# A sign network on two float32r parts instead of three bf16 parts

### Which function is being tuned?

```python
# third block (B = 4, L = 512, D = 512, hidden 2048)
up_w, down_w = sign(up_weight), sign(down_weight)
hidden = relu(einsum('bsd,hd->bsh', x, up_w) * up_scale)
out = einsum('bsh,dh->bsd', hidden, down_w) * down_scale
x = layernorm(x + out * output_scale)

# weights of the sixth block (w1, w2, w3, 512 x 1408 values or the reverse)
scale = 1.0 / clip(mean(abs(w)), 1e-05, None)
wq = clip(round(w * scale), -1.0, 1.0)
```

### What was edited?

Signs are stored as f32 and read as float32r. x and h are each split into a high float32r part and a low one, and TensorE multiplies both. ScalarE applies ReLU twice to each PSUM tile: once into the high part, once into f32 h; VectorE subtracts. One f32 buffer holds one ternary weight at a time, and each weight is loaded, summed, averaged and rounded within batch 0, 1 or 2; ScalarE's bf16 copy stands ahead of the next batch's ReLUs. Half of the up signs are loaded when the stage begins, and no longer ahead of it. The buffers of this stage are allocated at fixed places in the arena, which grows from 53000 to 53208 words.

```diff
-        for i in range(3):   # pe_up, pe_down: parts
+        for i in range(2):
...
-                ins = e.matmul(ps, s.up[:, k, m * P:(m + 1) * P], s.xp[i][:, k, :], start=(k == i == 0), stop=(k == C - 1 and i == 2))
+                ins = e.matmul(ps, s.up[m // 4][:, k, m % 4 * P:(m % 4 + 1) * P], s.xp[i][:, k, :], start=(k == i == 0), stop=(k == C - 1 and i == 1))
...
-                ins = e.matmul(ps, s.hp[i][:, m, t * P:(t + 1) * P], s.down[:, m, :], start=(m == i == 0), stop=(m == s.FC - 1 and i == 2))
+                ins = e.matmul(ps, s.hp[i][:, m, t * P:(t + 1) * P], s.down[:, m, :], start=(m == i == 0), stop=(m == s.FC - 1 and i == 1))
...
     # act_all
+                if m == 0 and b:
+                    s.act_weight(act, b - 1)
                 act.e.wait_ge(*R.at_filled(act, ("up", b, m)))
+                if m == 0 and b:
+                    act.e.wait_ge(*R.at_filled(act, ("y", b - 1, T - 1)))
+                e.activation(s.hp[0][:, m, :], R.bank(("up", b, m)), ACT.Relu, scale=s.us[:, m:m + 1]).then_inc(*act.up("sign_h_high"))
                 if s.FC * b + m >= 2:
                     act.e.wait_ge(*act.on("sign_h_parts", 0, s.FC * b + m - 1))
                 e.activation(s.h[:, m % 2, :], R.bank(("up", b, m)), ACT.Relu, scale=s.us[:, m:m + 1]).then_inc(*R.empty(act, ("up", b, m)))
-            if b:
-                s.act_weight(act, b - 1)
...
     # dve_x
-        e.tensor_copy(parts[0], ps).then_inc(*dve.up_step("sign"))
+        e.tensor_copy(high, ps).then_inc(*dve.up_step("sign"))
         dve.e.wait_ge(*dve.at_step("sign"))
-        e.tensor_tensor(rest, ps, parts[0], ALU.subtract).then_inc(*R.empty(dve, ("xT", b, t)))
-        dve.e.wait_ge(*R.at_emptied(dve, ("xT", b, t)))
-        e.tensor_copy(parts[1], rest).then_inc(*dve.up_step("sign"))
-        dve.e.wait_ge(*dve.at_step("sign"))
-        e.tensor_tensor(parts[2], rest, parts[1], ALU.subtract).then_inc(*dve.up("sign_x_parts"))
+        e.tensor_tensor(low, ps, high.bitcast(F32), ALU.subtract).then_inc(*R.empty(dve, ("xT", b, t)))
...
     # dve_h
-        dve_split3(dve, "sign", s.h[:, m % 2, :], s.hr[:, m % 2, :], [p[:, m, :] for p in s.hp]).then_inc(*dve.up("sign_h_parts"))
+        dve.e.wait_ge(*dve.on("sign_h_high", 0, s.FC * b + m + 1))
+        dve.e.tensor_tensor(s.hp[1][:, m, :], s.h[:, m % 2, :], s.hp[0][:, m, :].bitcast(F32), ALU.subtract).then_inc(*dve.up("sign_h_parts"))
...
     # dve_all, after the splits of the next x
+            if b < 3:
+                s.dve_sum(dve, b)
+            s.dve_y(dve, b, 1)
+            s.dve_y(dve, b, 2)
+            if b < 3:
+                s.dve_mean(dve, b)
+                s.dve_weight(dve, b)
+            s.dve_y(dve, b, 3)
...
-        s.w = carve(3, s.WF)
+        s.w, s.wq = carve(s.WF), carve(s.WF, dt=BF16)
...
-HALVES = ("d_parts", "d_signs", "d_w")
+HALVES = ("d_parts", "d_w")
```

More of the change, by code:

```diff
@@ L14 @@
 BF16 = mybir.dt.bfloat16
+F32R = mybir.dt.float32r
 ALU = mybir.AluOpType
@@ L25 @@
 ROUND = 1.5 * 2 ** 23
+WORDS = 53208
 class Signals:
@@ L159, with __init__ @@
 class Arena:
-    def __init__(self, tensor, start=0):
-        self.t, self.at = tensor, start
+    def __init__(self, tensor, start=0, place=None):
+        self.t, self.at, self.place = tensor, start, place
     def __call__(self, *shape, dt=F32):
         n = int(np.prod(shape))
-        words = n if dt == F32 else (n + 1) // 2
-        v = self.t[:, self.at:self.at + words]
+        words = (n + 1) // 2 if dt == BF16 else n
+        if self.place is not None:
+            self.at = -(-self.at // 8) * 8
+        if self.place is None:
+            v = self.t[:, self.at:self.at + words]
+        else:
+            v = self.place(self.at, words, F32R if dt == F32R else F32)[:, :]
         self.at += words
         assert self.at <= self.t.shape[1], self.at
-        if dt != F32:
+        if dt == BF16:
             v = v.bitcast(dt)
@@ L247 @@
 class Norm:
-    AT = 52960
+    AT = 53136
     def __init__(self, stage, carve):
@@ L253, in __init__ @@
         assert carve.at <= self.AT, carve.at
-        carve = Arena(carve.t, self.AT)
+        carve = Arena(carve.t, self.AT, carve.place)
         self.stats = carve(T, 6)
@@ L329 @@
 class Stage:
-    pool_works, unrolled, ONCE, EARLY, START = False, False, (), (), 0
+    pool_works, unrolled, ONCE, EARLY, START, PLACED = False, False, (), (), 0, False
     def turns(self, name):
@@ L414, in __init__ @@
         s.gate, s.og = carve(2, T, W), carve(T, W)
-        s.raw, s.sg = carve(512), carve(512, dt=BF16)
+        s.raw, s.sg = carve(512), carve(512)
         s.norm = Norm("delta", carve)
@@ L1699, in pe_all @@
             s.pe_turned(pe, B - 1, t)
[L1705 to L1714, removed]
 class SignFFN(Stage):
-    name, pool_works, unrolled = "sign", True, True
+    name, pool_works, unrolled, PLACED = "sign", True, True, True
     F = 2048
@@ L1727 @@
     WF = C * 1408
-    ONCE = ("sign_weights", "sign_late", "sign_up0", "sign_up1", "sign_down", "sign_out_scale", "sign_w_loaded0", "sign_w_loaded1", "sign_w_loaded2",
+    ONCE = ("sign_weights", "sign_late", "sign_up0", "sign_up1", "sign_up2", "sign_down", "sign_out_scale", "sign_w_loaded",
             "sign_ones", "sign_sums", "sign_means", "sign_rounded", "sign_quantised", "sign_w_stored", "sign_deq_stored", "sign_x0", "sign_x1", "sign_x2", "sign_x3")
     EARLY = ("sign_weights", "sign_x0", "sign_up0", "sign_up1")
-    RING = ("sign_filled", "sign_emptied_by_act", "sign_emptied_by_dve", "sign_dve_step", "sign_h_parts", "sign_x_parts", "sign_scaled", "sign_summed")
+    RING = ("sign_filled", "sign_emptied_by_act", "sign_emptied_by_dve", "sign_dve_step", "sign_h_high", "sign_h_parts", "sign_scaled", "sign_summed")
     def __init__(self, io, carve, ps, x_in, x_out):
@@ L1736, in __init__ @@
         s.early_from = carve.at
-        s.up = carve(C, s.F, dt=BF16)
+        first = carve(2, C, 512, dt=F32R)
         s.us, s.ident = carve(s.FC), carve(P)
@@ L1741, in __init__ @@
         assert carve.at <= X_AT
-        s.w = carve(3, s.WF)
+        dead_from = carve.at
+        s.w, s.wq = carve(s.WF), carve(s.WF, dt=BF16)
+        s.dead = (dead_from, carve.at)
         assert X_AT + 2 * T * D <= carve.at
-        s.dead = (carve.at - 3 * s.WF, carve.at - s.WF)
-        s.down = carve(s.FC, D, dt=BF16)
+        second = carve(2, C, 512, dt=F32R)
+        s.up = [first[:, 0], first[:, 1], second[:, 0], second[:, 1]]
+        s.down = carve(s.FC, D, dt=F32R)
         s.ds, s.os, s.ones = carve(D), carve(1), carve(P)
[L1747 to L1751, removed]
+        s.xp = [carve(C, L, dt=F32R) for _ in range(2)]
+        s.h, s.ys = carve(2, L), carve(2, L)
+        s.hp = [carve(s.FC, L, dt=F32R) for _ in range(2)]
         s.wsum, s.wmean, s.winv, s.wdeq = carve(4), carve(4), carve(4), carve(4)
@@ L1765, in plan, with sp_up @@
                 yield from ((("xT", b + 1, t), "dve") for t in range(T))
-            if b == 1:
-                yield ("total",), "dve"
-            yield from ((("y", b, t), "dve") for t in range(1, T))
+            yield ("y", b, 1), "dve"
+            yield ("y", b, 2), "dve"
+            if b < 3:
+                yield ("total", b), "dve"
+            yield ("y", b, 3), "dve"
+    def sp_up(self, sp, signal, q):
+        signs = self.io["d_signs"][:, :16, :].rearrange("p (c q) n -> p c q n", c=C)
+        sp.e.dma_start(self.up[q].bitcast(F32), signs[:, :, q]).then_inc(*sp.up(signal, 16))
     def sp_early(self, sp):
@@ L1774, in sp_early @@
         sp.e.dma_start(s.ident, io["c_masks"][:, 0, :]).then_inc(*sp.up(w, 16))
-        signs = io["d_signs"][:, :16, :].rearrange("p (c q) n -> p c q n", c=C)
-        up = s.up.rearrange("p c (q n) -> p c q n", n=512)
-        sp.e.dma_start(up[:, :, 0], signs[:, :, 0]).then_inc(*sp.up("sign_up0", 16))
+        s.sp_up(sp, "sign_up0", 0)
         sp.e.dma_start(s.us, io["C_us"]).then_inc(*sp.up(w, 16))
-        for q in range(1, 4):
-            sp.e.dma_start(up[:, :, q], signs[:, :, q]).then_inc(*sp.up("sign_up1", 16))
+        s.sp_up(sp, "sign_up1", 1)
     def sp_before(self, sp):
         s, io = self, self.io
-        sp.e.dma_start(s.down, io["d_signs"][:, 16:, :]).then_inc(*sp.up("sign_down", 16))
+        s.sp_up(sp, "sign_up2", 2)
+        s.sp_up(sp, "sign_up2", 3)
+        sp.e.dma_start(s.down.bitcast(F32), io["d_signs"][:, 16:, :]).then_inc(*sp.up("sign_down", 16))
         sp.e.dma_start(s.ds, io["C_ds"].partition_broadcast(P)).then_inc(*sp.up("sign_late", 16))
@@ L1787, in sp_before, with sp_load_weight @@
         s.sp_x(sp, 1)
-        for i, n in enumerate(("F_w1T", "F_w2T", "F_w3T")):
-            sp.e.dma_start(s.w[:, i].rearrange("p (c n) -> p c n", n=io[n].shape[1]), io[n].rearrange("(c p) n -> p c n", p=P)).then_inc(*sp.up(f"sign_w_loaded{i}", 16))
+        s.sp_load_weight(sp, 0)
+    def sp_load_weight(self, sp, i):
+        s, io, n = self, self.io, ("F_w1T", "F_w2T", "F_w3T")[i]
+        if i:
```

(91 more changed lines are left out.)

### Where does the old version spend its time?

One profiled execution on the slowest core, in us unless ns is written; L12 is line 12 of the kernel. 1 busy time (PEld: TensorE's weight loads), 2 busy tenths in 40 slices (PEclk: granted clock), 3 DMA queues, 4 the chain that ended last, 5 costly groups with the idle time before them and its releaser, 6 DMA issues.

```text
span 3399.3 us, 51800 instructions
## 1 busy us (share of the span) xinstructions
PE 2793.4 (82%) x20614; PEld 1403.9 (41%) x20662; DVE 2075.0 (61%) x3282; ACT 1400.1 (41%) x2513; POOL 1180.5 (35%) x1118
## 2 busy tenths in 40 slices
PE   5888888876777675599998989898868989899777
PEld 3665656543223232244443545444433333333243
DVE  3333232322898989887763565656646757576577
ACT  3333323322555454211114545454524646465555
POOL 0443333331766665400005343525233524242000
PEclk7888898878888888899998999999888999899999
DMA  2212121221221223121125242423336535352301
GB/s 84 70 48 66 45 69 40 62 54 44 106 100 45 87 76 99 64 92 42 42 83 155 89 120 84 120 83 107 131 71 117 102 69 116 67 111 62 115 25 38
DMA packets 209376, 271.73 MB, mean 80 GB/s; under 512 B 84640, under 2 KB 117824, under 8 KB 208240
## 3 DMA queue, kind: packets, MB, share of 16 engines
q1 hardware_dynamic: 209136, 268.42, 28.1%
HBM read 187.89 MB, written 54.92 MB: 71 GB/s over the span
## 4 chain that ended last, share of the span: by engine, by line
PE 40%; DVE 9%; issue 5%; ACT 4%; POOL 2%; DMA 1%; SPq 0%; ACTq 0%; DVEq 0%; POOLq 0%
PE ps L229 7%; PE ps L1846 5%; PE ps L1857 5%; PE ps L3363 4%; PE ps L3350 4%; PE ps L3336 3%; PE ps L3295 2%; PE ps L3327 2%; PE ps L2507 1%; PE ps L2515 1%; ACT arena L3441 1%; DVE arena L1427 1%; PE ps L2565 1%; DMA arena<-arena 1%; DVE arena L2770 1%
## 5 line engine op out<-in xcount | busy, mean ns | idle before, releaser
L229 PE MATMUL ps<-arena 128*128 128x512 f32 (+3 forms) x1280 | 470.4, 519 | 18.6 <-ACT arena L2607 6.1
L3540 DVE TENSOR_REDUCE arena<-ps 128x1 f32<-128x512 f32 x512 | 330.5, 686 | 222.8 <-PE ps L3336 221.3
L3441 ACT ACTIVATE arena<-ps 128x512 f32<-128x512 f32 x512 | 287.8, 597 | 276.6 <-PE ps L3350 273.0
L1459 POOL TENSOR_TENSOR arena<-arena 128x1024 f32<-128x1024 f32 x128 | 311.2, 2432 | 192.7 <-DVE arena L1451 192.7
L1475 PE MATMUL ps<-arena 128*128 128x512 f32 x512 | 267.3, 662 | 55.7 <-POOL arena L1459 55.5
L1451 DVE TENSOR_TENSOR_SCAN arena<-ps,arena 128x1024 f32<-128x1024 f32 x128 | 291.4, 2277 | 32.9 <-ACT ps L1442 32.9
L229 PEld LDWEIGHTS ps<-arena 128*128 128x128 f32 (+2 forms) x1296 | 192.3, 154 | 250.4 <-issue 170.8
L569 POOL TENSOR_TENSOR arena<-arena 128x31 f32<-128x31 f32 (+15 forms) x217 | 130.4, 601 | 323.9 <-DMA arena<-d_a 307.4
L1442 ACT ACTIVATE ps<-arena 128x511 f32<-128x511 f32 x256 | 165.1, 679 | 188.3 <-DVE arena L1451 188.1
L3350 PE MATMUL ps<-arena 99*128 99x512 bf16 x512 | 198.1, 390 | 43.6 <-ACT arena L3441 33.4
L3336 PE MATMUL ps<-arena 96*128 96x512 bf16 x512 | 201.2, 395 | 19.0 <-issue 15.3
(11 more groups left out here) (349 smaller groups left out, 5385.2 us busy)
## 6 DMA issues: line engine op xcount, KB each, us to landing
arena<-d_bc SPq DMA_DIRECT2D x32, 1024.0 KB, 5.6
arena<-d_x SPq DMA_DIRECT2D x28, 1024.0 KB, 6.8
arena<-d_parts SPq DMA_DIRECT2D x192, 128.0 KB, 4.7
d_x<-arena SPq DMA_DIRECT2D x80, 256.0 KB, 2.5
arena<-arena SPq DMA_DIRECT2D x128, 128.0 KB, 2.1
arena<-in_D_wlm SPq DMA_DIRECT2D x12, 1024.0 KB, 6.2
d_parts<-arena SPq DMA_DIRECT2D x32, 384.0 KB, 2.5
arena<-arena SPq DMA_DIRECT2D x16, 512.0 KB, 8.4
```

What stands on the lines that cost most here:

```text
L229: ins = pe.e.matmul(ps[:m, :n], lhsT(k), rhs(k), start=(k == 0), stop=(k == chunks - 1))
L1459: pool.e.tensor_tensor(h, h, s.bc[:, turn % s.SLOTS, 1], ALU.mult).then_inc(*pool.up("scan_hC"))
L3441: act.e.activation(s.E[:, k % 2, j], s.rexp.bank((u, i)), ACT.Exp).then_inc(*s.rexp.empty(act, (u, i)))
L3540: dve.e.tensor_reduce(s.mx[:, u % 2, t, h:h + 1], s.rmax.bank((u, m)), AX.X, ALU.max, negate=True).then_inc(*s.rmax.empty(dve, (u, m)))
```

### What were the times without the change?

| | before |
|---|---|
| time, median of 3 runs | 3408.48 us (3404.88 to 3414.64) |
| span of the profiled execution | 3399.3 us, granted clock 0.906 |
| TensorE busy over the span | 2793.4 us (82%) |
| VectorE busy | 2075.0 us (61%) |
| ScalarE busy | 1400.1 us (41%) |
| up products, line 1846 | 1439.0 to 1736.1 us of the span |
| down products, line 1857 | 1482.1 to 1777.6 us of the span |

### Faster or slower?

Faster: a run takes 2.7% less time than it did.

The changed kernel takes 3314.47 us (median of 4 runs, 3311.85 to 3316.54) against 3406.68 us for the kernel before (4 runs, 3398.22 to 3414.64). The ratio is 0.9729 with a 95% interval of 0.9706 to 0.9753: faster, by 92 us. The forecast was 3305 us, with 3286 to 3338 as its range.

A forecast was written before the change was run, and what follows sets the result against it. TensorE was taken to bound the sign stage; 3408 - 107 (products) - 4 (ahead of the first product) + 8 (held-up down products, stores, loads, placement) = 3305 us, 8 times in 10 between 3286 and 3338.

The forecast's parts named there:

- Float32r makes one pass: Sign stage products on TensorE: each float32r product takes one pass at bf16's spacing, 1,024 products in 226 us, 107 us less.
- The feared case of two passes: Rival, sign stage: each float32r product makes two passes, 445 us against 333, kernel about 3515 us; any slower result given 0.10.
- The spacing of a float32r product: Sign stage on TensorE: float32r products spaced like bf16 ones, 0.221 us each, 226 us for 1,024.
- A weight load that doesn't hide: Sign stage, case between the two: float32r weight load not hidden behind its shorter stream eats most of the gain; no own chance.
- Can ScalarE and VectorE follow: Sign stage: both stay below TensorE's 57 us a batch, but may hold up down products about 2 us a batch, 6 in all.
- Ahead of the first product: Before the sign stage's first product: two of four VectorE operations on each of four x tiles go, about 4 us less.
- Doubled sign stores: First stage: doubled sign stores, together with larger loads and a placement change, cost perhaps 2 us.

### Why was the prediction right, and which term was mis-sized?

**Main cause.** The kernel gains 92 us because TensorE, which bounds the sign stage before and after, makes 1,024 float32r products at 0.2334 us where it made 1,536 bf16 products at 0.2158 us: 239.0 us against 331.5 us, 92.5 us less. The trace has the stretch from the first to the last run of products 91.3 us shorter. With a third float32r product put back and all else of the change kept, the kernel took 3437.45 us, 123 us more, and was slower than before by 0.6% to 1.2%.

**Float32r makes one pass: right.** It was inferred from plain f32 leaving two records of twice the stream, and from two parts replacing three. The trace has one record a product, 394 ns long against 378 ns for bf16, and a spacing of 0.2334 us. The feared case of two passes, 0.435 us a product and 3515 us in all, did not come.

**The spacing of a float32r product: this term was mis-sized.** The prediction took bf16's, read as 0.221 us, and so 226 us for all products and 107 us saved. Two things were off. The bf16 spacing came from busy time over records, some of which are missing; in unbroken runs it is 0.2158 us. For back-to-back products at the higher of TensorE's two clocks the Trainium skill (TensorE: Matmul & The Clock Gate, section "Wait — 56ns, not 53.3ns?") has N / 2.4 GHz + about 2.5 ns from start to start, measured as 215.7 ns for 512 columns. By that rule, the trace agrees for bf16, with 215.8 ns at a granted clock of 1.00. And float32r is 8% wider, 0.2334 us. The saving in products is 92.5 us, 14 us less than forecast. That the forecast as a whole missed by only 9.5 us is in part luck: two other terms, below, missed the other way by 7 us together.

**A weight load that doesn't hide: ruled out as the main reason.** The prediction named it as a risk between the two outcomes. The load did grow, from 97 ns to 188 ns. The Trainium skill (TensorE: Matmul & The Clock Gate, section "Weight-path perf modes — Fast Weight Load (FWL) and DoubleRow") says that the fast load is on for 128 weights of a type other than FP32; these two loads fit that if float32r counts as FP32, though no run here shows which mode is in use. With 64 weight columns in most float32r products the load took 135 ns and the spacing only fell to 0.2317 us, while with 256 moving columns in most of them the spacing halved to about 0.118 us under the full load of 188 ns. So most of the added cost follows the streamed columns: as a fixed cost of each product it would have given about 0.1255 us there (an estimate, half of 0.2158 us and 17.6 ns). What on that side causes it was not tried.

**Can ScalarE and VectorE follow: right, and better than forecast.** The prediction set 6 us for down products held up by ScalarE's second activation and VectorE's late weight work. The chain of the stage shows none: between the first product and the last, TensorE waits for nobody. In the up stretch of one batch, 31 us long, ScalarE is busy 22.27 us and VectorE 17.72 us. The prediction took VectorE's four operations on a tile of h as 2.8 us; two of them are casts of 0.43 us, so they took 2.24 us, and the one that is left takes 0.69 us: 1.55 us less a tile, and not 2. VectorE fits all the same. The lighter split was needed: when only the third bf16 product was dropped from the kernel before, it took 3337.00 us, 71 us less instead of the 111 us of the count (512 x 0.2158 = 110.5). At the down products TensorE waited 25.7 us for VectorE's old split, and the granted clock was 0.77 on average in one stretch with waits.

**Ahead of the first product: right.** From the first transpose to the first product there were 14.5 us and are 9.4 us: 5.1 us less, against about 4 us forecast for the two dropped operations on each x tile. With half of the up signs loaded later, TensorE did not wait for signs: its first product starts 0.1 us after VectorE has made the last low part of x.

**Doubled sign stores, put at perhaps 2 us together with larger loads and the new placement: no cost seen where they are.** A store of 256 KB lands in 2.1 us, against 1.7 us for 128 KB, but the last sign tile of the first block is made at 692.5 us of the span, against 692.9 us before.

**What the sum leaves open.** The stage itself shrank by 91.3 + 5.1 = 96.4 us, the profiled span by 84.5 us. It began 2 us later. As much is there by 25 us of the span: 32 small products at the start of the first block take 7.01 us in place of 4.98 us, and the next line's first product starts at 24.2 us against 22.1 us. It starts at 23.7 to 24.1 us in the three variations of the changed kernel and at 21.1 us with only the third bf16 product dropped, so this small delay goes with the change in all six kernels profiled; its cause stays open. What follows the start of the last down product took 1631.5 us against 1621.7 us, in code that the change doesn't touch. Single executions scatter as widely there: with only the third bf16 product dropped it took 1626.3 us, and with the three variations of the changed kernel 1626.2 to 1630.4 us. Seven further runs of the kernel before lay between 3390.52 and 3413.05 us. A later cost of a few microseconds is not told apart from this scatter.

### What carries over to other kernels?

When an engine is full through a stage, count its instructions and find their spacing in an unbroken run of the chain; busy time over recorded instructions is off where records are missing. Before dropping a third of the bounding work, see whether what feeds it keeps up: here, dropping the products alone lost 40 of 111 us, with TensorE waiting for VectorE and a lower clock beside it. The next limit is near, since with half-width products in most places a batch still took 51.9 us against 61.7 us, and TensorE waited for ScalarE and VectorE.

### What did the runs show of the hardware that was not expected?

A float32r product of 128 x 128 by 512 columns is spaced 0.2334 us at a granted clock of 1.00, 8% more than bf16's 0.2158 us, and about 0.118 us at 256 columns. Its weight load takes 188 ns for 128 columns and 135 ns for 64, yet 53 ns less of load moved the spacing by 1.7 ns only. In the kernel with 256 moving columns, weight loads of 188 ns were even sustained at one every 0.118 us, so the duration that the trace gives a load is not the time for which it holds TensorE up.
